# A six-stage decoder on eight cores: the engine programs merge the two lanes and the weight steps in another order

## The diff under test

`run` now takes the place of every step from a table `PLAN`, by stage, engine and label, with one number for each of the four sequences (turn 1 lane 0, turn 1 lane 1, turn 2 lane 0, turn 2 lane 1), and one for an extra. All steps' functions, their waits and signals and the number of instructions are as before; each step has a label in place of its offset. Only the order within each engine's queue is another.

```diff
-STAGES = 6
+STAGES = ("window", "context", "routed", "delta", "biased", "quantised")
...
-STARTS = [
-    15.0, 19.1, 292.4, 298.7,
...
-    10255.8, 10292.8, 10900.6, 10940.1,
-    11600.3, 11654.0, 12475.8, 12544.9
-]
+PLAN = {
+    "window": {
...
+        "vector": {
...
+            "top.0": (13.50, 18.48, 54.80, 64.79), "sub.0": (14.76, 19.74, 56.06, 66.05), "top.1": (15.99, 20.98, 57.30, 67.29),
+            "sub.1": (17.25, 22.24, 58.56, 68.54), "pT_dve": (23.47, 28.12, 63.25, 75.32), "rsum": (40.75, 45.66, 69.78, 82.00),
...
+    "routed": {
...
+            "split_bias_dve": (29.82,), "xn": (130.10, 131.52, 153.41, 158.55), "top": (132.61, 133.90, 158.93, 160.65),
...
+    "delta": {
...
+            "spread_rows.0": (219.55, 241.63, 354.36, 376.44), "spread_rows.1": (226.39, 242.50, 361.20, 377.32),
+            "project_v.0": (227.29, 247.64, 362.10, 382.46), "project_v.1": (230.71, 251.06, 365.52, 385.87),
+            "first8.0": (234.12, 254.47, 368.93, 389.28), "first8.1": (235.96, 256.20, 370.77, 391.01),
...
+            "decay_constants_dve": (59.79,), "bound_decay_dve": (64.48,), "normalise": (178.92, 184.10, 316.68, 318.98),
...
+            "column.1": (227.81, 242.99, 362.63, 377.80), "column.2": (228.46, 244.10, 363.27, 378.92),
...
+            "scale_weights_pool.0": (69.74,), "scale_weights_pool.1": (74.35,), "scale_weights_pool.2": (80.08,),
+            "scale_weights_pool.3": (101.37,), "g_rows": (197.59, 202.21, 332.41, 337.02),
...
+    "quantised": {
...
+            "scale_dve.0": (35.29,), "scale_dve.1": (35.87,), "cut_dve.0.0.6": (36.42,), "cut_dve.0.6.12": (41.34,),
+            "cut_dve.0.12.18": (49.78,), "cut_dve.1.0.5": (70.37,), "cut_dve.1.5.9": (78.03,),
...
+            "quantise_pool.0.0": (54.13,), "quantise_pool.0.1": (59.35,), "quantise_pool.0.2": (64.57,),
+            "quantise_pool.1.0": (85.25,), "quantise_pool.1.1": (90.98,), "quantise_pool.1.2": (96.20,),},
...
 def run(eng, name, stages):
-    steps = [(time, -1, k, f, None, ()) for stage in stages for k, (time, engine, f) in enumerate(stage.extras) if engine == name]
-    for n in range(STAGES * B):
-        stage, turn, lane = stages[n // B], n % B // LANES + 1, n % LANES
-        if name in stage.engines:
-            steps += [(STARTS[n] + time, n, k, f, stage, (lane, turn)) for k, (time, f) in enumerate(stage.engines[name](eng))]
+    steps = []
+    for number, (stage, title) in enumerate(zip(stages, STAGES)):
+        times = PLAN[title].get(name, {})
+        steps += [(times[label][0], -1, k, f, None, ()) for k, (label, engine, f) in enumerate(stage.extras) if engine == name]
+        made = stage.engines[name](eng) if name in stage.engines else ()
+        for b in range(B):
+            steps += [(times[label][b], number * B + b, k, f, stage, (b % LANES, b // LANES + 1)) for k, (label, f) in enumerate(made)]
...
-        return [(105.37, make_xnT_ps), (152.94, make_qkv_ps), (178.47, make_scores(0)), (207.41, make_scores(1)),
...
+        return [("xnT_ps", make_xnT_ps), ("qkv_ps", make_qkv_ps), ("scores.0", make_scores(0)), ("scores.1", make_scores(1)),
...
-                 [(490.11, "vector", split_bias_dve), (0.00, "sync", place_bias_sync)], at, g,
+                 [("split_bias_dve", "vector", split_bias_dve), ("place_bias_sync", "sync", place_bias_sync)], at, g,
...
-                 [(17.66, "gpsimd", scale_weights_pool(0)), (234.19, "gpsimd", scale_weights_pool(1)),
-                  (666.58, "gpsimd", scale_weights_pool(2)),
-                  (1075.03, "gpsimd", scale_weights_pool(3)),
-                  (469.50, "vector", decay_constants_dve),
-                  (1276.52, "scalar", decay_constants_act), (1456.73, "vector", bound_decay_dve)], at, g,
...
-                  (470.70, "gpsimd", quantise_pool(0, 0)), (570.76, "gpsimd", quantise_pool(0, 1)),
-                  (570.77, "gpsimd", quantise_pool(0, 2)), (357.94, "vector", scale_dve(1)),
```

More of the change, by code:

```diff
@@ L109, in __init__ @@
         self.ready, self.extras, self.at, self.g, self.engines = ready, extras, at, g, engines
-STARTS = [
-    15.0, 19.1, 292.4, 298.7,
-    563.5, 568.2, 1144.6, 1149.8,
-    1713.3, 1800.1, 2171.2, 2243.0,
-    2615.3, 2687.8, 6417.5, 6490.4,
-    10255.8, 10292.8, 10900.6, 10940.1,
-    11600.3, 11654.0, 12475.8, 12544.9
-]
-def run(eng, name, stages):
-    steps = [(time, -1, k, f, None, ()) for stage in stages for k, (time, engine, f) in enumerate(stage.extras) if engine == name]
-    for n in range(STAGES * B):
-        stage, turn, lane = stages[n // B], n % B // LANES + 1, n % LANES
-        if name in stage.engines:
-            steps += [(STARTS[n] + time, n, k, f, stage, (lane, turn)) for k, (time, f) in enumerate(stage.engines[name](eng))]
+PLAN = {
+    "window": {
+        "tensor": {
+            "xnT_ps": (9.15, 9.30, 47.01, 48.39), "qkv_ps": (9.74, 10.38, 47.54, 49.17), "scores.0": (11.20, 15.59, 49.81, 54.83),
+            "scores.1": (13.40, 17.79, 52.00, 57.02), "pT_ps.0": (19.99, 23.27, 59.22, 68.37),
+            "pT_ps.1": (22.24, 27.15, 60.88, 70.87), "pv.0": (36.32, 39.73, 61.91, 72.19), "pv.1": (38.03, 41.44, 64.51, 76.58),
+            "oT_ps": (43.15, 46.27, 70.39, 82.62), "out": (43.67, 46.80, 71.74, 83.14),},
+        "scalar": {
+            "xnT": (9.40, 9.71, 47.22, 48.85), "qv": (10.48, 11.12, 48.28, 49.91), "exp.0": (16.02, 22.21, 57.32, 67.31),
+            "exp.1": (21.17, 26.09, 59.81, 69.80), "pT_act": (35.26, 36.29, 60.85, 71.12), "oT": (43.36, 46.48, 70.84, 82.83),},
+        "vector": {
+            "xn": (7.92, 8.28, 46.57, 47.99), "set_ones_dve": (8.64,), "k": (10.48, 11.18, 48.37, 54.10),
+            "top.0": (13.50, 18.48, 54.80, 64.79), "sub.0": (14.76, 19.74, 56.06, 66.05), "top.1": (15.99, 20.98, 57.30, 67.29),
+            "sub.1": (17.25, 22.24, 58.56, 68.54), "pT_dve": (23.47, 28.12, 63.25, 75.32), "rsum": (40.75, 45.66, 69.78, 82.00),
+            "o": (41.04, 45.95, 70.07, 82.29), "x_new": (46.25, 47.66, 76.56, 83.56), "stats": (46.95, 49.07, 77.32, 84.69),},
+        "gpsimd": {
+            "rstd": (47.69, 49.80, 79.52, 90.42),},
+    },
+    "context": {
+        "tensor": {
+            "xnT_ps": (83.58, 87.27, 108.37, 109.34), "proj_ps": (84.71, 88.24, 109.70, 112.26),
[5 rows of a table added]
+        "scalar": {
[4 rows of a table added]
+        "vector": {
+            "second_variance": (76.88, 83.89, 106.09, 106.94), "both_deviations": (82.59, 85.40, 107.38, 108.35),
[6 rows of a table added]
+            "pT_dve": (100.70, 102.00, 124.72, 126.02), "x_new": (105.76, 106.61, 129.78, 131.19),
+            "stats": (110.04, 110.74, 130.48, 131.90),},
+        "gpsimd": {
+            "second_root": (78.97, 84.69, 106.55, 107.41), "rstd": (110.77, 111.48, 131.22, 132.63),},
+    },
+    "routed": {
+        "tensor": {
+            "xnT_ps": (130.53, 132.14, 153.81, 158.95), "first_ps": (131.07, 132.67, 154.34, 159.48),
[5 rows of a table added]
+        "scalar": {
+            "xnT": (130.76, 132.35, 154.02, 159.16), "exp": (133.07, 135.12, 159.45, 161.11),
+            "shs": (133.44, 136.77, 161.48, 163.16), "xsT.0": (138.45, 139.06, 163.55, 166.42),
+            "xsT.1": (140.71, 145.07, 165.81, 170.61), "hT.0": (141.58, 145.94, 167.12, 171.48),
+            "hT.1": (143.55, 147.90, 169.08, 173.44),},
+        "vector": {
+            "split_bias_dve": (29.82,), "xn": (130.10, 131.52, 153.41, 158.55), "top": (132.61, 133.90, 158.93, 160.65),
+            "sub": (132.81, 134.10, 159.13, 160.85), "rsum": (133.47, 136.80, 161.14, 161.57),
+            "score": (133.67, 137.00, 161.33, 161.77), "best": (134.34, 137.26, 162.00, 162.35),
[5 rows of a table added]
+            "x_new": (153.08, 158.22, 178.62, 183.77), "stats": (153.79, 159.36, 179.34, 185.14),},
+        "gpsimd": {
+            "xs.0": (133.93, 137.26, 161.59, 163.75), "xs.1": (135.01, 138.34, 162.67, 164.83),
+            "rstd": (154.52, 160.10, 180.07, 185.87),},
+    },
+    "delta": {
+        "tensor": {
+            "turn_x": (178.55, 185.24, 318.55, 319.39), "project_gates": (179.91, 187.15, 319.08, 321.20),
[20 rows of a table added]
+        "scalar": {
+            "decay_constants_act": (63.09,), "keep_xT": (179.59, 186.84, 318.76, 319.60),
+            "keep_ba": (180.22, 189.48, 319.39, 322.43), "gate_exps": (185.17, 190.49, 320.76, 323.35),
[10 rows of a table added]
+        "vector": {
+            "decay_constants_dve": (59.79,), "bound_decay_dve": (64.48,), "normalise": (178.92, 184.10, 316.68, 318.98),
[36 rows of a table added]
+            "add_x": (316.35, 318.65, 451.16, 453.47), "stats": (317.06, 319.36, 452.08, 454.38),},
+        "gpsimd": {
+            "scale_weights_pool.0": (69.74,), "scale_weights_pool.1": (74.35,), "scale_weights_pool.2": (80.08,),
+            "scale_weights_pool.3": (101.37,), "g_rows": (197.59, 202.21, 332.41, 337.02),
+            "diagonal_blocks.0": (211.39, 219.47, 346.20, 354.28), "diagonal_blocks.1": (214.29, 222.37, 349.11, 357.18),
```

(66 more changed lines are left out.)

163 lines of the change are left out of this document (85 added, 78 removed), and 96 rows, old and new, of the table PLAN.

## The program it belongs to

```python
x = x + L0_attn(_layernorm(x), ...)            # window attention, 16 heads of 8, window 64
x = x + L0_xattn(_layernorm(x), ctx_1024, ...) # attention to 77 context rows, 8 heads of 64, a second layernorm
x = x + L0_ffn(_layernorm(x), ...)             # 8 experts, the best 2 by a softmax router, plus a shared one
x = x + L1_attn(_layernorm(x), ...)            # gated delta rule: 16 heads, state 64 x 64, step by step:
#   S = S * exp(g_t);  S = S + k_t (v_t - S^T k_t) b_t;  o_t = S^T q_t
x = x + L1_xattn(ctx_1024, ctx_1024, _layernorm(x), ...)  # attention with biases, 16 heads of 8
x = x + L1_ffn(_layernorm(x), ...)             # weights cut to three values per row; 8 experts, the best one, plus a shared one
```

## Where the time went without the edit

| | before |
|---|---|
| time, median of 3 | 613.12 us |
| span of the profiled execution, its slowest core (7) | 614.1 us |
| spans of the 8 cores | 605.6 to 614.1 us |
| TensorE busy | 506.8 us (83%) |
| VectorE busy | 375.1 us (61%) |
| ScalarE busy | 174.5 us (28%) |
| GpSimd busy | 135.8 us (22%) |
| chain that ended last | PE 56%, DVE 28%, SyncE's queue 6%, DMA 3%, ACT 3% |

### Profiler output for the unedited kernel

One profiled execution on the slowest core, in us unless ns is written; L12 is line 12 of the kernel. 1 busy time (PEld: TensorE's weight loads), 2 busy tenths in 40 slices (PEclk: granted clock), 3 DMA queues, 4 the chain that ended last, 5 costly groups with the idle time before them and its releaser, 6 DMA issues.

```text
span 614.1 us, 8372 instructions; the slowest of 8 cores (605.6 to 614.1 us)
## 1 busy us (share of the span) xinstructions
PE 506.8 (83%) x3372; PEld 412.0 (67%) x3372; DVE 375.1 (61%) x901; ACT 174.5 (28%) x365; POOL 135.8 (22%) x74
## 2 busy tenths in 40 slices
PE   1997918476597979899899997999899996878976
PEld 1256207356486767864499996954589996767976
DVE  2087998675554656739945536759844555674364
ACT  1540003032044453255010133354020332422531
POOL 1000870472403030244014004343033004000000
PEclk9997658676668959799999998999999997868879
DMA  6969000000000000000000000000000000000000
GB/s 145 255 184 306 3 1 2 0 2 0 1 0 1 1 1 2 1 1 1 0 1 2 1 2 0 2 0 2 0 1 1 2 2 1 1 0 1 1 10 9
DMA packets 12067, 14.50 MB, mean 24 GB/s; under 512 B 3942, under 2 KB 9974, under 8 KB 11388
## 3 DMA queue, kind: packets, MB, share of 16 engines
q1 hardware_dynamic: 12028, 13.96, 7.9%
HBM read 13.68 MB, written 0.27 MB: 23 GB/s over the span
## 4 chain that ended last, share of the span: by engine, by line
PE 56%; DVE 28%; SPq 6%; DMA 3%; ACT 3%; issue 2%; POOL 2%; DVEq 0%
PE ps L984 7%; PE ps L1001 7%; PE ps L974 6%; SPq L1822 6%; PE ps L910 5%; PE ps L623 4%; DMA s_wqkv<-in_L_attn_conv 3%; PE ps L1659 3%; DVE s_n L1201 2%; PE ps L1668 2%; PE ps L1439 2%; DVE s_wout L878 2%; PE ps L1428 2%; PE ps L392 2%; PE ps L1028 2%
## 5 line engine op out<-in xcount | busy, mean ns | idle before, releaser
L974 PEld LDWEIGHTS ps<-s_xc,s_nb 128*128 128x128 f32 x384 | 44.8, 192 | 8.7 <-DVE s_xc L1267 6.8
L974 PE MATMUL ps<-s_xc,s_nb 128*128 128x128 f32 (+3 forms) x384 | 46.0, 275 | 4.9 <-DVE s_xc L1267 4.9
L984 PEld LDWEIGHTS ps<-s_tc,s_gd 128*128 128x128 f32 x384 | 44.8, 192 | 1.9 <-issue 1.9
L984 PE MATMUL ps<-s_tc,s_gd 128*128 128x128 f32 (+3 forms) x384 | 45.8, 274 | 0.0
L169 POOL TENSOR_TENSOR rstd<-spread,minus_half 128x1 f32<-128x1 f32 x20 | 11.3, 566 | 152.7 <-DVE spread L161 152.7
L1133 POOL TENSOR_TENSOR s_nb<-s_n,s_join 128x1024 f32<-128x1024 f32 x8 | 18.9, 2361 | 73.5 <-PE ps L974 73.5
L910 PE MATMUL ps<-s_xnT,s_wqkv 128*128 128x128 f32 x256 | 31.5, 289 | 0.0
L910 PEld LDWEIGHTS ps<-s_xnT,s_wqkv 128*128 128x128 f32 x256 | 31.2, 205 | 0.0
L216 PE MATMUL ps<-s_kq,s_qT 32*128 32x512 f32 x32 | 30.8, 1058 | 0.0
L872 POOL TENSOR_TENSOR s_wqkv<-s_wqkv,s_wqkv_raw 128x2048 f32<-128x2048 f32 x4 | 18.2, 4569 | 54.7 <-DMA s_wqkv<-in_L_attn_conv 54.7
L1142 POOL TENSOR_TENSOR s_norm<-s_norm,minus_half 128x16 f32<-128x16 f32 x4 | 11.6, 2905 | 75.5 <-DVE s_norm L1333 75.5
(11 more groups left out here) (297 smaller groups left out, 1187.0 us busy)
## 6 DMA issues: line engine op xcount, KB each, us to landing
s_wqkv<-in_L_attn_conv SPq DMA_DIRECT2D x4, 1024.0 KB, 15.8
s_n<-in_L_ffn_expert_w SPq DMA_DIRECT2D x1, 1024.0 KB, 7.8
s_wqkv_raw<-in_L_attn_WqkvT SPq DMA_DIRECT2D x1, 1024.0 KB, 9.5
s_wkv<-in_L_xattn_Wkv SPq DMA_DIRECT2D x1, 512.0 KB, 7.4
s_w<-in_L_ffn_w1T SPq DMA_DIRECT2D x1, 512.0 KB
s_w<-in_L_ffn_w2T SPq DMA_DIRECT2D x1, 512.0 KB
s_w<-in_L_ffn_w3T SPq DMA_DIRECT2D x1, 512.0 KB
s_wz<-in_L_attn_WzT SPq DMA_DIRECT2D x1, 512.0 KB, 7.4
```

The source lines that it names most:

```text
L974: mm = nc.tensor.matmul(high(l, h, some.start, some.stop), nb[l][:, EACH * h + i, :], flat_of(xc[l], h)[:, some], start=True, stop=True)
L984: mm = nc.tensor.matmul(high(l, h, 256 + some.start, 256 + some.stop), gd[l][:, EACH * h + i, :], flat_of(tc[l], h)[:, some], start=True, ...
```

## Timing with the edit

The edit cost 3.0% of the run time.

The kernel after the change takes 632.38 us, the median of 6 runs (628.92 to 632.76), against 612.67 us for the kernel before, measured beside it (6 runs, 611.11 to 615.17): a ratio of 1.030, with an interval of 1.0267 to 1.0331. It is slower.

The account below looks back on a forecast made before the run. The prediction took the gain as the waits that the old queue order makes and the new one doesn't: 613 less 10, 11, 6 and 1 gives 585 us, range 561 to 606.

Parts of the forecast that it names:

- The context stage: Second turn of the context attention: two multiplies of 7.69 us and a copy of 5.02 fall under 1 us each, 11 us together.
- The context stage's clock: Rest of the context stage, at a granted clock of 0.64: less idleness may give back some 6 us, an estimate.
- The front: VectorE before its small constants: bias split and lane 0's second-turn score reductions come before the weight wait, some 10 us off.
- The delta stage: Longest stage, TensorE busy 128.57 of 140 us at clock 0.96: both orders fill it about equally, so 0 us.
- The named way to the other side: Staggered lanes leave TensorE gaps in both delta turns, clock 0.96 to about 0.85, some 34 us lost, about 619; slower 0.11.
- The last two stages: Biased and quantised stages at the kernel's end: 1 us gained.

## Looking back

### Why the prediction was wrong

The forecast was 585 us, 28 us faster; the kernel became 19.7 us slower by the medians. **The main cause is the new order of two groups of steps, after which TensorE does the matmuls behind them at a granted clock of 1.2 in place of 2.4 GHz.** The first group is ScalarE's row sums of the last stage's weights, which in the window stage now stand in front of copies that TensorE waits for; the second is the biased stage's own steps. With the row sums put ahead of ScalarE's exponentials the changed kernel took 12.7 us less (619.70 us), with the biased stage's steps back in their former order 12.2 us less (620.15), and with both it took 609.32 us, 0.9928 of the kernel before (0.9902 to 0.9953). What is left of the change after these two is a gain of 0.7%. In the biased stage the loss is the clock; in the window stage it is a wait and the clock after it. Why the clock falls where it does, the runs don't show.

**The context stage, forecast 11 us faster from operations no longer stretched: right in mechanism, in part by luck in size.** GpSimd now quantises the first matrix before its large multiplies and is done with large operations before the context stage's second turn. The two multiplies that took 7.69 us together now take 0.87, the second turn's copy of 5.02 us takes 0.18, and the stage went from 77.6 to 66.6 us. But the forecast left out the first turn's copy, which was stretched to 4.48 us before and is short now, and a product of 128x1 which is stretched to 4.82 us beside GpSimd now; the two happen to cancel. All five operations were on the chain of work that ended last while they were stretched. No run tests this part by itself.

**The context stage's clock, forecast 6 us more from less idleness: not there.** Over its first 42 us, which is all that the forecast had read, the granted clock was 0.64 before and 0.63 after, though TensorE was busy for 37.1 of those 42 us in place of 27.5; over the whole stage it was 0.67 and 0.69. The stage's whole gain is the 11 us.

**The front, forecast 10 us faster: wrong by 16 us.** It took VectorE's arrival at the constants, 62.91 us, as fixed, and counted what the new order puts ahead of them. That part came true: the bias step went from 5.07 to 0.28 us, and the constants took 15.2 us (79.86 to 95.1), where they and that step together had taken 26. But lane 0's score steps of the second turn, which now come ahead of them, need TensorE's scores, and TensorE was late. The new order sets ScalarE's row sums in front of two copies that TensorE waits for: it stood for 5.12 us, its clock fell from 1.0 to 0.5, and the 64 products p v took 13.82 us, where they take 7.21 at full clock. The clock stayed at 0.50 from 46 to 92 us, and the score steps ended at 79.9 us. So VectorE came to the constants 17 us later, and the stage ended at 116.4 us in place of 110.1. With the row sums ahead of ScalarE's exponentials VectorE came 9.4 us earlier, at 70.49, and the stage ended at 107.0. Even then the front gained 3.1 us on the slowest core, and 0.9 by the median of the eight, and not 10: the score steps put ahead of the constants end later than the weights land (62.91), and a quantising step of VectorE that takes 0.4 us elsewhere is stretched to 4.6 beside GpSimd. The low clock did not go either: from 49 to 81 us it was 0.52. What came back was TensorE's wait (4.7 us) and the time of the 64 products (6.6 us). The step that failed was to price what the change moves on VectorE and GpSimd and not to look at what it sets ahead of ScalarE's copies.

The Trainium skill, TensorE: Matmul & The Clock Gate, section HAM oscillation, says that waits between TensorE's bursts let its clock drop back, so that the next burst begins cold. The trace agrees here: 5.12 us idle, then 13.82 us for the 64 products.

**The delta stage, forecast 0: nearly right.** It lost 1.6 us of 272.8, its clock 0.94 in place of 0.96 and TensorE busy for 127.84 in place of 128.57 of 140 us in the first turn. The named way to the other side, that the staggered lanes would cost the clock in this stage 34 us, fell: the right danger, a lost clock, was looked for in the wrong stage.

**The last two stages, forecast 1 us faster: wrong by 13.6 us.** The biased stage went from 46.1 to 56.7 us and the last from 46.1 to 48.1. In the biased stage the same 264 matmuls took TensorE 47.7 us in place of 38.5, at a clock of 0.65 in place of 0.80. The step that failed: the forecast had no row of these stages, took their durations as given, and put down 1 us of gain without a reason. Of the biased stage's 10.6 us, 9.2 are TensorE's busy time and the other 1.4 its idle time. Two runs show that they come from the order, through the clock: with the former order on all engines the stage is 46.1 us long at clock 0.80; and with every transpose of the stage done twice, 64 matmuls more, TensorE's busy time stays at 47.9 us, the clock goes to 0.78, and the whole kernel takes 626.93 us, less than without them. Putting back TensorE's own queue alone is not enough: the kernel then took 636.29 us, since ScalarE and VectorE still delivered in the new order and TensorE waited for them.

**What stays open.** The new order of the biased stage put alone into the kernel before cost that stage 4.5 us and not 10.6, the same on all eight cores to within 0.3 us; so something around the stage has a share in the loss, and the runs don't say what. The routed stage's 3.1 us (4.3 by the median of the cores) was not tested. The last stage's 2.0 us was not explained: it took 48.5 us with the biased stage in its former order and 45.8 with that stage's transposes done twice. The trace of the changed kernel is of one of its two executions near 629 us; where the other four lose a further 3.5 us was not seen. A hint: in the traces with the biased stage's order put back, in whole or on TensorE alone, the slowest core ends the routed stage 3.1 us later than in the trace of the changed kernel (248.3 and 245.2 us), though all that stands ahead of the biased stage is the same.

### What to carry to other kernels

A reorder of queues doesn't leave durations as they are: before summing waits, follow what each moved step is put in front of on its own engine, above all copies that TensorE needs next, and read the clock slices of the stages that the change touches. After the run, compare TensorE's busy time stage by stage for the same number of matmuls: where it grows, the granted clock of that stage is the first thing to read. The growth is not yet a loss: with the two places undone TensorE is still 18 us busier than in the kernel before (525.0 and 506.8 us), and the kernel is faster. And a change that loses in sum can hold a gain: undoing the two places that lost clock turned 3% slower into 0.7% faster.

### What the runs showed of the hardware that was not expected

- The granted clock fell at 537 us, from 2.4 to 1.2 GHz, while TensorE was busy for 100% of the time by the trace (10.5 of 10.5 us from 530 us), in a run of 48 products p v. A gap is not the only thing that comes ahead of a fall. The Trainium skill, TensorE: Matmul & The Clock Gate, section Part 1: The HAM clock gate, describes the two levels as idle and busy. The trace differs: 44.3 of 46 us busy at 0.50 (46 to 92 us), and in the kernel before 12.0 of 12 us busy at 0.51 (66 to 78 us).
- Adding 64 transposes to a stage at low clock cost it nothing: 56.4 us against 56.7, with 328 matmuls against 264 and a clock of 0.78 against 0.65.
- VectorE's constants still stretched beside GpSimd's large operations: eight 128x128 multiplies took 14.96 us, and a multiply of 128x16 right behind them, when GpSimd's had ended (93.8 us), 0.16 us.
